# Layer 2 of a macaron block: where VectorE computes the statistics and shifts of the last two row tiles

## What was changed

Before, `vector_between` of layer 2 had VectorE compute tile 15's statistics and tile 14's shift behind the first job's `split_h`, and tile 15's shift behind the second job's. After it, tile 15's statistics and tile 14's shift stand in `vector_resume`, ahead of all jobs of layer 2, and tile 15's shift stands behind the first job's `split_x`. Layer 1 keeps its order.

```diff
+    def shift_rows(dve, layer, t):
+        dve.wait_ge(rstd_done, nth_beside(layer, t) + 1)
+        if t >= BESIDE[layer] + 2:
+            dve.wait_ge(xn_done, SUB * (t - 1))
+        dve.scalar_tensor_tensor(shifted[t % 2][:], mv[t % 2][:, :, 0], -1.0, rstd[t % 2][:], ALU.mult, ALU.mult)\
+           .then_inc(shift_done, 1)
+
     def vector_between(dve, layer, i, routing):
-        t = BESIDE[layer] + i + layer
-        if t < TILES:
+        t = BESIDE[layer] + i
+        if layer == 0 and t < TILES:
             row_stats(dve, layer, t)
-        t = BESIDE[layer] + i - (1 - layer)
-        if BESIDE[layer] <= t < TILES:
-            dve.wait_ge(rstd_done, nth_beside(layer, t) + 1)
-            if t >= BESIDE[layer] + 2:
-                dve.wait_ge(xn_done, SUB * (t - 1))
-            dve.scalar_tensor_tensor(shifted[t % 2][:], mv[t % 2][:, :, 0], -1.0, rstd[t % 2][:], ALU.mult, ALU.mult)\
-               .then_inc(shift_done, 1)
+        t = BESIDE[layer] + i - 1
+        if layer == 0 and BESIDE[layer] <= t < TILES:
+            shift_rows(dve, layer, t)
...
     def vector_resume(dve):
...
                                  ALU.mult, ALU.mult).then_inc(shift_late, 1)
+        dve.wait_ge(m["ret_updated"], SEQS)
+        row_stats(dve, 1, BESIDE[1] + 1)
+        shift_rows(dve, 1, BESIDE[1])
...
         split_x(mine[0])
+        if layer == 1:
+            shift_rows(dve, 1, BESIDE[1] + 1)
         for i, job in enumerate(mine):
```

## The program it belongs to

```python
def _moe_forward(x, Wfc_s, bfc_s, Wproj_s, bproj_s, Wr, Wfc, bfc, Wproj, bproj):
    shared = new_gelu(xf @ Wfc_s + bfc_s) @ Wproj_s + bproj_s
    topk_p, topk_i = jax.lax.top_k(softmax(xf @ Wr), 2)
    topk_p = topk_p / jnp.sum(topk_p, axis=-1, keepdims=True)
    ...
    for e in range(8):
        h = new_gelu(xf @ Wfc[e] + bfc[e]) @ Wproj[e] + bproj[e]
        routed = routed + h * gate[:, e:e + 1]
    return shared + routed

x = L0_attn_x                                   # 32 x 256 tokens of 128 numbers
x = x + 0.5 * ffn(layernorm(x))                 # layer 1 of the FFN
x = x + retention(layernorm(x))                 # 32 sequences, 16 heads
x = x + 0.5 * ffn(layernorm(x))                 # layer 2, the same weights
```

## Where the time went without the edit

| what | value |
|---|---|
| time, median of 3 runs | 1486.21 us (1485.35 to 1486.6) |
| the profiled execution's own time | 1484.72 us |
| span of the profiled execution | 1482.9 us |
| TensorE (PE) busy | 1298.0 us, 88% |
| VectorE (DVE) busy | 1096.8 us, 74% |
| ScalarE (ACT) busy | 1008.9 us, 68% |
| GpSimd (POOL) busy | 929.4 us, 63% |
| mean granted TensorE clock | 0.956 |

### Its profile

One profiled execution on the slowest core, in us unless ns is written; L12 is line 12 of the kernel. 1 busy time (PEld: TensorE's weight loads), 2 busy tenths in 40 slices (PEclk: granted clock), 3 DMA queues, 4 the chain that ended last, 5 costly groups with the idle time before them and its releaser, 6 DMA issues.

```text
span 1482.9 us, 31229 instructions
## 1 busy us (share of the span) xinstructions
PE 1298.0 (88%) x10776; PEld 1024.3 (69%) x10776; DVE 1096.8 (74%) x2353; ACT 1008.9 (68%) x1860; POOL 929.4 (63%) x772
## 2 busy tenths in 40 slices
PE   5698899989999499999999989996798999999950
PEld 5476678868877367777777666775687888888840
DVE  5777867655878588889888887873677666888862
ACT  1376568877887277777777657774677888888620
POOL 2288506883565368888856548886635882566476
PEclk9999999999999599999999999997999999999985
DMA  9614436765765454544534424431135775776122
GB/s 288 185 38 153 141 117 190 233 180 172 216 204 155 137 172 144 165 156 150 171 115 144 138 95 148 140 133 44 37 95 166 206 221 163 215 227 202 49 74 77
DMA packets 204989, 224.54 MB, mean 151 GB/s; under 512 B 17824, under 2 KB 159520, under 8 KB 204832
## 3 DMA queue, kind: packets, MB, share of 16 engines
q1 hardware_dynamic: 146208, 167.98, 37.0%
q0 software_dynamic: 16384, 33.59, 7.4%
q10 hardware_dynamic: 42240, 20.98, 4.7%
HBM read 132.29 MB, written 90.19 MB: 150 GB/s over the span
## 4 chain that ended last, share of the span: by engine, by line
PE 44%; DVE 8%; issue 5%; ACT 5%; POOL 2%; DMA 1%; ACTq 0%; POOLq 0%; DVEq 0%; SPq 0%
PE psum L1232 6%; PE psum L1267 6%; PE psum L1252 5%; PE psum L474 3%; PE psum L493 3%; PE psum L495 3%; PE psum L494 3%; PE psum L476 3%; PE psum L475 3%; PE psum L1307 2%; DVE ret_masked L1550 2%; ACT ffn_h L617 2%; PE psum L1203 1%; PE psum L458 1%; PE psum L506 1%
## 5 line engine op out<-in xcount | busy, mean ns | idle before, releaser
L1060 POOL DMA_INDIRECT ring<-y_slots,slot x256 | 283.3, 1107 | 194.9 <-DMA y_slots<-ffn_y_rows 79.7
L969 DVE TENSOR_TENSOR ffn_h_lo<-ffn_h,ffn_h_hi 128x1024 fp32r<-128x1024 f32 x224 | 274.5, 1226 | 7.8
L1034 POOL DMA_INDIRECT x_slots<-ffn_xn_late,slot x128 | 159.4, 1245 | 128.1 <-DVE slot L874 89.7
L617 ACT ACTIVATE ffn_h<-psum,ffn_w_up 128x512 f32<-128x512 f32 (+1 forms) x384 | 214.9, 616 | 20.8 <-PE psum L476 16.3
L959 DVE TENSOR_TENSOR ffn_x_lo<-psum,ffn_x_hi 128x512 fp32r<-128x512 f32 x112 | 77.3, 690 | 177.7 <-ACT ffn_x_hi L592 177.4
L1406 ACT ACTIVATE ret_absed<-ret_masked 128x1536 f32<-128x1536 f32 x128 | 189.8, 1483 | 1.9 <-PE psum L1267 0.8
L1034 POOL DMA_INDIRECT x_slots<-xn_early,slot x128 | 145.4, 1136 | 62.0 <-issue 33.8
L1550 DVE TENSOR_TENSOR ret_masked<-psum,ret_mask 128x512 f32<-128x512 f32 x256 | 174.5, 682 | 12.5 <-PE psum L1232 11.8
L1669 POOL TENSOR_TENSOR ret_ssum<-ret_ssum,ret_power 128x32 f32<-128x32 f32 x32 | 173.8, 5430 | 15.2 <-DVE ret_ssum L1574 15.1
L1400 ACT ACTIVATE ret_masked<-psum 128x256 f32<-128x256 f32 x256 | 98.4, 384 | 120.1 <-DVE ret_masked L1550 119.5
L967 DVE CAST ffn_h_hi<-ffn_h 128x1024 fp32r<-128x1024 f32 x224 | 155.1, 693 | 5.3 <-PE psum L495 4.9
(11 more groups left out here) (198 smaller groups left out, 3069.1 us busy)
## 6 DMA issues: line engine op xcount, KB each, us to landing
ffn_w_up<-up_rows SPq DMA_DIRECT2D x96, 514.0 KB, 4.3
qk_copies<-ret_parts SPq DMA_DIRECT2D x128, 256.0 KB
ret_qk<-qk_copies SPq DMA_DIRECT2D x32, 1024.0 KB
ffn_xj<-x_slots SPq DMA_DIRECT2D x80, 256.0 KB, 4.4
y_slots<-ffn_y_rows ACTq DMA_DIRECT2D x80, 256.0 KB
x_slots<-ffn_y_rows SPq DMA_DIRECT2D x40, 256.0 KB, 4.1
up_rows<-ffn_w_down SPq DMA_DIRECT2D x8, 512.0 KB, 4.2
ring<-y_slots,slot POOLq DMA_INDIRECT x256, 2.9
```

The lines of the kernel that those rows point to most:

```text
L617: last = act.activation(to[:, cols], up_ps[c % UP_RING][:, cols], ACT.Gelu_apprx_tanh, bias=added[:, c:c + 1])
L969: dve.tensor_tensor(h_lo[s][:], buf[:], h_hi[s][:].bitcast(F32), ALU.subtract).then_inc(lo_done, 1)
L1034: pool.indirect_dma_start(m["x_slot_rows"][half], slots_of(half, k), xn_rows(half * HALF + k // 2), None)\
L1060: pool.indirect_dma_start(ring[:, k % G_RING, :], None, m["y_slot_rows"][half], slots_of(half, k % BLOCKS))\
```

## Timing with the edit

Faster: a run takes 0.74% less time than it did.

| what | before | after |
|---|---|---|
| median of five runs each | 1486.6 us (1485.35 to 1490.62) | 1477.29 us (1474.26 to 1478.86) |
| ratio after / before | | 0.9926, 95% interval 0.9909 to 0.9942 |
| the profiled execution's own time | 1484.72 us | 1477.55 us |
| its span | 1482.9 us | 1475.8 us |

The kernel became faster, by 9.3 us between the medians; the interval of the ratio stands for 8.6 to 13.5 us of 1486.6. The two profiled executions lie 7.2 us apart.

What follows compares the result with a forecast made beforehand. At layer 2's start an order of work bounds TensorE: ScalarE waits for VectorE's shifts. Both TensorE stops go, 7.8 us, plus perhaps 1 us of clock; about 9 us less, minus a few tenths, gives 1477.3 us, range 1475.0 to 1481.5.

Steps and rivals of the forecast that it cites:

- the moved statistics fit into VectorE's idle time before the first split: Start of layer 2: tile 15's statistics, 1.37 us, fit VectorE's 1.75 us idle; first split on time or tenths late.
- tile 15's shift would be ready because GpSimd is freed: Early in layer 2: GpSimd no longer stands 12.36 us before tile 15's statistics, so that shift goes about 12 us earlier.
- The slower ending that had been named: VectorE at tile 15's shift: GpSimd's scatter holds it up about 12.36 us; near 1490 us; slower by over 0.2%, chance 0.02.
- about 1 us more comes back through TensorE's clock: After TensorE's first stop: some ten matmuls took 0.63 instead of 0.39 us; without the stop perhaps 1 us returns.
- the scatter moves ahead by more than the jobs do: First routed jobs of layer 2: GpSimd's scatter gains more than the jobs, so these do not eat the gain.
- nearly all is carried to the end, less a few tenths: Kernel's end: gathers wait for routed jobs' stores, which move too; about 9 us less, minus tenths for VectorE's routing.

## Review

### Why the prediction was right

The forecast was 1477.3 us, in a range of 1475.0 to 1481.5 us; the measured median is 1477.29 us. That the two agree to a hundredth is luck: the five runs lie between 1474.26 and 1478.86 us, and the forecast took off about 9 us from a median of 1486.21 us, where 9.3 us from 1486.6 us were measured. The mechanism is what the runs bear out.

The main cause of the gain: ScalarE no longer stands for tile 14's and tile 15's shift in front of the GELU of the next job. Before, it stood 10.8 us in two waits, and TensorE, with its PSUM banks full, stopped twice for 7.8 us; after, the trace shows neither wait nor stop, and at the fourth job of layer 2 the changed kernel is 9.43 us further, counted from the first. With tile 15's shift put back alone, one wait (4.7 us) and one stop (2.9 us) came back, and the kernel took 1479.29 us. The interval of that time overlaps the changed kernel's, so how much of the gain each of the two waits is worth stays open.

The 9.43 us can be split. These are the windows of the first three jobs, from one job's rounding of its rows by ScalarE to the next one's, of the kernel before and, behind them, of the changed kernel; PEclk is TensorE's granted clock:

```profile
core 0: us, PE busy (x) PEld busy (x) DVE busy (x) ACT busy (x) POOL busy (x), PEclk, DMA share, GB/s
1030.13:1036.47 6.34, 4.78 (x16) 3.65 (x16) 0.69 (x1) 3.19 (x5) 0.30 (x1) 0.67 0.55 178
1036.47:1047.60 11.13, 4.91 (x17) 3.76 (x18) 5.55 (x14) 4.65 (x11) 3.92 (x5) 0.86 0.03 12
1047.60:1057.67 10.07, 7.12 (x36) 5.57 (x36) 4.51 (x6) 5.03 (x10) 7.94 (x8) 0.98 0.14 47
```

```profile
1030.86:1037.46 6.60, 5.03 (x16) 3.85 (x16) 1.02 (x5) 3.20 (x5) 5.38 (x7) 0.64 0.61 200
1037.46:1042.51 5.05, 3.68 (x18) 3.06 (x19) 4.34 (x5) 4.67 (x10) 3.83 (x5) 1.00 0.15 52
1042.51:1048.97 6.46, 6.46 (x36) 5.33 (x35) 4.43 (x5) 5.36 (x11) 5.24 (x5) 1.00 0.10 33
```

TensorE is idle for 10.73 us of them before and for 2.94 us after, 7.79 us less: the two stops. It is busy for 16.81 us before and for 15.17 us after, 1.64 us less for almost the same number of matmuls.

Point by point:

- That the moved statistics fit into VectorE's idle time before the first split was right: they and tile 14's shift ended 0.47 us before ScalarE's rounded rows were there, so the first split was not delayed.
- That tile 15's shift would be ready because GpSimd is freed was right: VectorE waited 0.36 us for it. The slower ending that had been named, a long wait of VectorE there, did not occur.
- That about 1 us more comes back through TensorE's clock was right in kind and a little low. Before, matmuls took 0.63 us behind the first stop, at a granted clock of 0.50 for 2.6 us, the lower of its two levels (1.2 of 2.4 GHz); after, the second job's stretch is at 1.00 and its matmuls of 512 columns take 0.39 to 0.50 us. TensorE's busy time over the three jobs fell by 1.64 us, of which 1.23 us lie in the second job's stretch.
- That the scatter moves ahead by more than the jobs do was right, and weighed more than the sentence on it told. GpSimd's last scatter of the first half ended at 1084.7 us before and at 1073.1 us after, 11.6 us earlier, while the fourth job came 8.7 us earlier. With the scatter held back by 10.1 us and all else as in the changed kernel, TensorE stood 5.05 us for the first routed job's rows, and the time was 1484.11 us. With the statistics early alone, so that only the scatter gains, the time did not change: 1487.43 us beside 1487.55 us. The earlier scatter makes nothing by itself; it keeps what the shifts gain.
- That nearly all is carried to the end, less a few tenths, fits the medians, 9.3 us apart, but not the profiled pair: 7.85 of the 9.43 us were left at the last job. Of this loss 1.5 us fell between the twelfth and the fourteenth job. These windows, columns as above, of the changed kernel and, behind them, of the kernel before run over the eleventh and the twelfth job, in which TensorE stops twice for VectorE's routing in either kernel; TensorE's granted clock was 0.84 and 0.82 after the change and 1.00 before:

```profile
1101.27:1111.81 10.54, 8.06 (x42) 6.75 (x41) 9.97 (x29) 6.21 (x14) 0.00 (x0) 0.84 0.25 75
1111.81:1121.24 9.43, 7.48 (x29) 5.69 (x28) 7.74 (x11) 5.60 (x12) 4.57 (x4) 0.82 0.43 128
```

```profile
1109.95:1120.38 10.43, 7.96 (x48) 6.81 (x47) 9.86 (x29) 6.16 (x15) 0.00 (x0) 1.00 0.27 79
1120.38:1129.43 9.05, 5.54 (x29) 4.35 (x28) 7.85 (x11) 5.32 (x11) 4.26 (x3) 1.00 0.44 131
```

The first of the two stops was as long in both, 2.48 us after and 2.47 us before; behind it the changed kernel's matmuls soon took 0.63 us, and this slower work filled part of the second stop, 1.95 us against 3.51 us. The fall does not need the moved shifts. With the statistics alone early, the kernel ran these jobs within 0.8 us of the kernel before, had the same two stops (2.47 and 3.51 us), and its granted clock fell too, in the stretch of the twelfth job:

```profile
1120.76:1131.30 10.54, 7.03 (x24) 5.27 (x23) 7.85 (x11) 5.54 (x12) 5.26 (x5) 0.68 0.39 118
```

In three further kernels, two with a part of the change taken back and one with the scatter held, it fell there as well, to between 0.68 and 0.84; of the six profiled executions only that of the kernel before stayed at 1.00. So the 1.5 us look like good luck of that one execution and not like a loss by the change, as far as one execution of each can show. Another 0.73 us was lost before layer 2 began, where the kernels do the same work: its first job's rounding began between 1027.77 and 1030.86 us in the six executions.

### What to carry to other kernels

A small operation that another engine waits for belongs where its inputs are ready and its own engine has nothing to do, not behind the large work that happens to be next: here about 1.5 us of VectorE work in the wrong place cost TensorE two stops, 7.8 us. When it is moved, ask which other engine runs behind the same wait: a kernel that runs ahead needs its later data ahead by as much, and with the scatter left behind some 7 of 11 us were given back about 40 us later. Take the lead of one kernel over the other at a recurring event, job by job: it shows in which job a gain arises and in which it is lost, which the end times alone do not. One profiled execution is not enough for the size of a loss: compare it with the others before the change is blamed for it.

### What the runs showed of the hardware that was not expected

A short stop of TensorE can cost more than its own length. Behind a stop of 2.94 us in the kernel with tile 15's shift put back, its matmuls took 0.63 us until about 1053.6, some 6 us after they had started again, and then 0.39 us. Behind the second stop of the kernel before, of 2.95 us, the clock stayed high (0.39 us). The difference between two executions can be as large without any change in the work ahead: at the start of layer 2 the first job's stretch had a granted clock of 0.67 before, 0.64 after the change and 1.00 in the profiled execution with the scatter held, with the same work in front of it. The Trainium skill, on the page "TensorE: Matmul & The Clock Gate", part 1, says that the array's clock is gated by how busy it has lately been and that the number of slow matmuls differs from run to run of the same kernel. These traces agree with the second of these, 0.67 and 1.00 behind the same work, though in different kernels with one profiled execution each. For a forecast it means that the clock's share of a removed stop is uncertain by a microsecond or more in any one execution: a stop of some 2.9 us cost no slow matmuls in one of them and almost 6 us of them in another.
